# All projections ahead of the attention loop, rotated queries through DRAM, and all sum pieces of the down weight beside gate and up

### What does this kernel compute?

```python
def reference(x, wq, wk, wv, wo, w_gate, w_up, w_down):
    xn = _layernorm(x)
    return x + attn(xn, wq, wk, wv, wo) + ffn(xn, w_gate, w_up, w_down)

def attn(x, wq, wk, wv, wo):            # 32 heads of 64, 8 key/value heads, causal
    q, k = rope(x @ wq), rope(x @ wk)
    v = x @ wv
    weight = softmax(causal(q @ k.T / sqrt(64)))
    return (weight @ v) @ wo

def qlinear(x, w):                      # x to int8 by row, w to -1, 0, 1
    ws = mean(abs(w)) + 1e-5
    wq = clip(round(w / ws), -1, 1)
    xs = max(abs(x), axis=-1) / 127 + 1e-5
    xq = clip(round(x / xs), -128, 127)
    return (xq @ wq.T) * xs * ws

def ffn(x, w_gate, w_up, w_down):       # 2048 -> 8192 -> 2048
    return qlinear(silu(qlinear(x, w_gate)) * qlinear(x, w_up), w_down)
```

### What does the change do?

The attention part of the program is now three stages. In the first, 20 steps normalise and quantise the 16 tiles, project keys, values and the first quarter of the queries and transpose them, with eight single PSUM banks in turn. In the second, the other 48 query projections run one weight quarter at a time; every fourth rotation is DVE's, the others are POOL's; 48 pieces of gate and up are summed beside them. The rotated, transposed queries of all 64 jobs are stored in DRAM and read back by tile. The third stage is the attention loop alone, on the old ring of three pairs, with 208 pieces of gate and up spread evenly over blocks 12 to 520, and six buffers for pieces instead of one for each engine. The output sums are copied by DVE to SBUF and scaled by POOL; ACT copies the shifts. All 128 pieces of the down weight are summed in the first 22 steps of gate and up, six to a step (five to a step in 16 steps before), and the ternary forms of down are made in the 41 steps after them (47 before). Cut to its core:

```diff
+Q_JOBS = [(i, p) for p in range(NP) for i in range(NT)]
+STEPS = NT + 4
...
+def rope_by_vector(r):
+    return r >= ROPE1 and r % 4 == 3
...
+NSLOT = 6
+P_PIECES = len(Q_JOBS) - NT
+A_FIRST = 12
+A_LAST = 520
+
...
+def piece_block(n):
+
+    return A_FIRST + (n - P_PIECES) * (A_LAST - A_FIRST) // (NPIECE - P_PIECES)
...
-NA = 16
+NA = 22
+ND = 6
...
+    wsl = tuple(at(65536 + 16384 * k, 16 * 512, BF16) for k in range(4))
...
+    xs = tuple(at(k, D, F32) for k in (163840, 172032, 114688, 122880))
...
+    wp = tuple(at(k, 1024, F32) for k in (163840, 167936, 172032, 176128, 184320, 106496))
...
             wait_free(t, key)
-            t.matmul(bank(key), msh[u % 2], identb[:].unsqueeze(1).broadcast_to([128, 4, 128]),
-                     start=True, stop=True).then_inc(filled(key))
+            rows = msh[u % 2].rearrange("p (h c) -> p h c", h=4)
+            for hh in range(4):
+                ins = t.matmul(bank(key)[:, hh * 128:(hh + 1) * 128], rows[:, hh], identb[:],
+                               start=True, stop=True)
+            ins.then_inc(filled(key))
...
             wait_read(t, ("exp", u, s))
             if s == 0 and u:
-                t.wait_ge(v_ao, u)
+                t.wait_ge(v_of, u)
...
+        for i in range(STEPS):
+            if i < NT:
+                if i == 0:
+                    t.wait_ge(d_w[0], 16)
+                job_seen(t, ("xt", i, 0))
+                job_seen(t, ("xt", i, 1))
+                project(("k", i), i, wsl[0])
+            if i + 1 < NT:
+                x_flip(i + 1)
+            if 0 <= i - 2 < NT:
+                if i == 2:
+                    t.wait_ge(d_w[1], 16)
+                project(("v", i - 2), i - 2, wsl[1])
+            if 0 <= i - 1 < NT:
+                rot_flip(("k", i - 1))
+            if i < NT:
+                xq_flip(i)
+            if i >= 4:
+                if i == 4:
+                    t.wait_ge(d_w[2], 16)
+                project(("q", i - 4, 0), i - 4, wsl[2])
+            if i >= 5:
+                rot_flip(("q", i - 5, 0))
...
+        for m in range(NT, len(Q_JOBS)):
+            i, p = Q_JOBS[m]
+            if i == 0:
+                t.wait_ge(d_w[2 + p], 16)
+            project(("q", i, p), i, wsl[(2 + p) % 4])
+            if m != NT + 1:
+                rot_flip(("q",) + Q_JOBS[m - 1 if m == NT else m - 2])
+        rot_flip(("q",) + Q_JOBS[-2])
+        rot_flip(("q",) + Q_JOBS[-1])
+
+        for b in range(8):
+            t.wait_ge(seen[b], len([key for key, n in JOB.items() if n % 8 == b]))
+        t.wait_ge(d_q[0], 16)
...
-                if b == v // NP:
-                    wait_read(t, ("kt", b))
+                if b == 0 and v % NP == 0:
+                    t.wait_ge(d_q[v // NP % 3], 16 * (v // NP // 3 + 1))
                 max_scores(v, b)
-            if s == 0 and u + 3 < NU:
-                if u == 0:
-                    t.wait_ge(d_wq[3], 16)
-                if p == 1:
-                    wait_read(t, ("xt", i + 1, 0))
-                    wait_read(t, ("xt", i + 1, 1))
-                queries(u + 3)
-            if s == side_step(u) and i + 1 < NT:
-                if p == 0:
-                    x_flip(i + 1)
-                elif p == 1:
-                    project(("k", i + 1), i + 1, wk, 512, 0)
...
 
-        def shift_evict(u):
-            key = ("sh", u)
-            wait_full(v, key)
-            v.tensor_mul(sh[u % 2], bank(key), bmask).then_inc(read(key))
-
-        def out_scale(u):
-            v.wait_ge(s_linv, u + 1)
+        def out_copy(u):
             if u >= 2:
-                v.wait_ge(d_aT[u % 2], 16 * (u // 2))
-            v.tensor_mul(ao[u % 2], pO[:], linv).then_inc(v_ao)
-
-        def absum(k):
-            v.wait_ge(d_pu, 16 * (k + 1))
-            v.reduce_sum(wsums[:, 128 + k:129 + k], wpu, axis=AXX, apply_absolute_value=True).then_inc(v_abs)
+                v.wait_ge(p_ao, u - 1)
+            v.wait_ge(t_av, ST0[u + 1])
+            v.tensor_copy(of[u % 2], pO[:]).then_inc(v_of)
+
+        def absum(n):
+            v.wait_ge(d_p[n % NSLOT], 16 * (n // NSLOT + 1))
+            v.reduce_sum(sums_of(n), wp[n % NSLOT], axis=AXX, apply_absolute_value=True).then_inc(v_abs)
...
+        for m in range(NT, len(Q_JOBS)):
+            r = ROPE["q", Q_JOBS[m][0], Q_JOBS[m][1]]
+            if rope_by_vector(r):
+                rope(r)
+            if m != NT + 1:
+                q_evict(m - 1 if m == NT else m - 2)
+            if not piece_by_scalar(m - NT):
+                absum(m - NT)
+            if m == len(Q_JOBS) - 1:
+                q_evict(m - 1)
+                q_evict(m)
...
             max_block(w, 0)
             shift_parts(w)
-            shift_evict(w)
         for st, (u, s) in enumerate(BLK):
-            i, p, n = u // NP, u % NP, n_max(u)
...
-            for w in shift_of(st):
-                shift_evict(w)
+            for n in pieces_at(st):
...
         for w in last_weighted(NB - 1):
...
+        for m in range(NT, len(Q_JOBS)):
+            rot_evict(("q",) + Q_JOBS[m])
+            if piece_by_scalar(m - NT):
+                absum(m - NT)
...
+        def q_store(m):
+            i, p = Q_JOBS[m]
+            job_seen(y, ("qt", i, p))
+            y.dma_start(qT_d.ap()[:, i * D + p * 512:i * D + (p + 1) * 512], qto[m % 2]).then_inc(d_qT[m % 2], 16)
+
+        def q_load(i):
+            y.wait_ge(d_qT[i % 2], 16 * ((i + 3 * NT) // 2 + 1))
+            if i >= 3:
+                wait_full(y, ("exp", NP * (i - 2) - 1, n_max(NP * (i - 2) - 1) - 1))
+            y.dma_start(qts[i % 3], qT_d.ap()[:, i * D:(i + 1) * D]).then_inc(d_q[i % 3], 16)
+
+        def piece_load(n):
+            if n >= NSLOT:
+                piece_seen(y, n - NSLOT)
+            y.dma_start(wp[n % NSLOT], pre_src(n)).then_inc(d_p[n % NSLOT], 16)
+
...
+        for m in range(NT, len(Q_JOBS)):
+            if m != NT + 1:
+                q_store(m - 1 if m == NT else m - 2)
+            if m >= 3 * NT + 8 and m % 2 == 0 and m < 3 * NT + 14:
+                q_load((m - 3 * NT - 8) // 2)
+            while loaded < m - NT + 4:
+                piece_load(loaded)
+                loaded += 1
...
+            if i + 2 < NT:
                 x_cast(i + 2)
-
+            if i < NT:
+                rope(ROPE["k", i])
+            if i >= 4:
+                rope(ROPE["q", i - 4, 0])
+            if i == NT - 1:
+                g.wait_ge(v_xq, NT)
+                w_load(3, wqs[:, :, 512:1024])
+            if i == NT:
+                job_done(g, ("k", NT - 1))
+                w_load(4, wqs[:, :, 1024:1536])
+            if i == STEPS - 1:
+                job_done(g, ("v", NT - 1))
+                w_load(5, wqs[:, :, 1536:2048])
+        for r in range(ROPE1, len(ROPE_KEY)):
+            if not rope_by_vector(r):
+                rope(r)
+
+        job_done(g, ("q",) + Q_JOBS[-1])
```

More of the change, by code:

```diff
@@ L124, in ring_uses, with rope_jobs, rope_slot, rope_before @@
         use("xt", 0, half)
[L125 to L135, removed]
+    for i in range(STEPS):
+        if i < NT:
+            use("k", i)
+        if i + 1 < NT:
+            for half in range(2):
+                use("xt", i + 1, half)
+        if 0 <= i - 2 < NT:
+            use("v", i - 2)
+        if 0 <= i - 1 < NT:
+            use("kt", i - 1)
+        if i < NT:
+            for half in range(2):
+                use("xq", i, half)
+        if i >= 4:
+            use("q", i - 4, 0)
+        if i >= 5:
+            use("qt", i - 5, 0)
+    for m in range(NT, len(Q_JOBS)):
+        use("q", *Q_JOBS[m])
+        use("qt", *Q_JOBS[m - 1 if m == NT else m - 2]) if m != NT + 1 else None
+    use("qt", *Q_JOBS[-2])
+    use("qt", *Q_JOBS[-1])
+    return n
+def rope_jobs():
+    r = []
+    for i in range(STEPS):
+        if i < NT:
+            r.append(("k", i))
+        if i >= 4:
+            r.append(("q", i - 4, 0))
+    return r + [("q",) + job for job in Q_JOBS[NT:]]
+JOB = projection_jobs()
+ROPE_KEY = rope_jobs()
+ROPE = {key: r for r, key in enumerate(ROPE_KEY)}
+ROPE1 = 2 * NT
+def rope_slot(r):
+    return r % 2 if r < ROPE1 else r % 4
+def rope_before(r):
+    if r < 2 or ROPE1 + 2 <= r < ROPE1 + 4:
+        return None
+    return r - 2 if r < ROPE1 + 2 else r - 4
+def rope_by_vector(r):
+    return r >= ROPE1 and r % 4 == 3
+def rope_count(r):
+    return sum(rope_by_vector(a) == rope_by_vector(r) for a in range(r + 1))
+def flip_of(key):
+    return ("kt", key[1]) if key[0] == "k" else ("qt", key[1], key[2])
+def ring_uses():
+    n = {}
+    def use(*key):
+        n[key] = len(n)
     for v in range(2):
@@ L164, in ring_uses, with piece_by_scalar, piece_count, pieces_at @@
     return n
[L167 to L175, removed]
-RING = ring_uses()
-ROPE = rope_uses()
-ROPE_KEY = {r: key for key, r in ROPE.items()}
+RING = ring_uses()
+NPIECE = 256
+NSLOT = 6
+P_PIECES = len(Q_JOBS) - NT
+A_FIRST = 12
+A_LAST = 520
+def piece_by_scalar(n):
+    return n % 2 == 0 if n < P_PIECES else (n * 7) % 13 < 7
```

(129 more changed lines are left out.)

514 lines of the change are left out of this document (204 added, 310 removed).

### What did one profiled run look like?

How to read it: one execution, slowest core, us unless ns; L and a number is a source line. 1 busy time by engine, 2 the same in 40 slices (tenths; PEclk the granted TensorE clock), 3 DMA queues, 4 the chain that set the end, 5 groups by cost and what they waited for, 6 DMA issues and landing times.

```text
span 4585.1 us, 61564 instructions; the slowest of 8 cores (4535.5 to 4585.1 us)
## 1 busy us (share of the span) xinstructions
PE 3967.4 (87%) x20886; PEld 1624.2 (35%) x20886; DVE 2801.5 (61%) x3008; ACT 1830.1 (40%) x2102; POOL 1108.9 (24%) x926
## 2 busy tenths in 40 slices
PE   2678887888888878999999999999999869798989
PEld 1222222222222223444444444444444324343434
DVE  1466766777767762245556888888788762535341
ACT  1245555565556552025664545554545310000000
POOL 2222222111111110001212223223322223544430
PEclk7788999999999999999999999999999989899999
DMA  9155544333332374867776666666666587887865
GB/s 151 54 155 165 157 130 132 118 116 105 105 101 87 104 166 148 266 196 229 230 225 182 208 202 200 215 203 208 204 195 212 166 263 241 250 257 240 256 204 183
DMA packets 368034, 829.31 MB, mean 181 GB/s; under 512 B 58450, under 2 KB 218484, under 8 KB 347124
## 3 DMA queue, kind: packets, MB, share of 16 engines
q1 hardware_dynamic: 282580, 607.24, 44.0%
q0 software_dynamic: 66720, 184.57, 13.4%
q10 hardware_dynamic: 18432, 33.56, 2.3%
HBM read 699.43 MB, written 146.82 MB: 185 GB/s over the span
## 4 chain that ended last, share of the span: by engine, by line
PE 43%; DVE 17%; DMA 16%; DVEq 8%; issue 8%; ACT 4%; POOL 2%; ACTq 1%; POOLq 0%; SPq 0%
PE pair L757 12%; PE pair L666 12%; PE pair L493 5%; DMA arena<-wuT 4%; PE pair L646 4%; DMA wdq_s<-arena 3%; DVE mx L835 3%; PE pair L560 2%; DVE arena L1011 2%; DMA arena<-h_s 2%; DMA arena<-wdT 2%; PE pair L546 2%; DMA y<-arena 2%; DMA arena<-wgT 2%; PE pair L564 1%
## 5 line engine op out<-in xcount | busy, mean ns | idle before, releaser
L666 PE MATMUL pair<-arena 128*128 128x512 f16 x7168 | 1570.1, 381 | 74.6 <-ACT arena L1307 38.2
L666 PEld LDWEIGHTS pair<-arena 128*128 128x128 f16 x7168 | 700.3, 98 | 943.9 <-issue 119.9
L757 PE MATMUL pair<-arena 128*128 128x512 fp8e4 x3584 | 803.6, 387 | 110.7 <-DVE arena L1141 36.8
L1266 ACT ACTIVATE arena<-arena,zerov,wsinv 128x1024 int16<-128x1024 f32 x384 | 466.5, 1234 | 719.9 <-PE pair L666 283.4
L1214 ACT ACTIVATE arena<-pair 128x1024 bf16<-128x1024 f32 x544 | 550.5, 1021 | 357.3 <-PE pair L550 356.1
L835 DVE TENSOR_REDUCE mx<-pair 128x2 f32<-128x1024 f32 x384 | 466.8, 1223 | 152.1 <-PE pair L518 146.4
L757 PEld LDWEIGHTS pair<-arena 128*128 128x128 f16 x3584 | 353.7, 99 | 560.4 <-issue 157.9
L1623 POOL TENSOR_TENSOR arena<-arena 128x1024 f32<-128x1024 f32 x96 | 252.6, 2631 | 780.1 <-DVE arena L1023 780.1
L493 PE MATMUL pair<-arena 128*128 128x512 bf16 x1536 | 376.7, 402 | 70.1 <-DVE arena L824 30.1
L1023 DVE TENSOR_TENSOR arena<-pair,arena 128x1024 f32<-128x1024 f32 x192 | 234.4, 1221 | 279.5 <-PE pair L666 226.1
L1568 POOL TENSOR_TENSOR arena<-arena 128x512 f32<-128x512 f32 x80 | 102.0, 1275 | 1133.5 <-ACT arena L1203 1122.2
(11 more groups left out here) (130 smaller groups left out, 4207.9 us busy)
## 6 DMA issues: line engine op xcount, KB each, us to landing
arena<-wgT SPq DMA_DIRECT2D x256, 512.0 KB, 4.2
arena<-wuT SPq DMA_DIRECT2D x256, 512.0 KB, 5.2
arena<-wdT SPq DMA_DIRECT2D x256, 512.0 KB, 5.3
arena<-wdq_s SPq DMA_DIRECT2D x112, 1024.0 KB, 7.1
h_s<-arena POOLq DMA_DIRECT2D x128, 512.0 KB, 5.6
arena<-h_s POOLq DMA_DIRECT2D x128, 512.0 KB, 7.6
arena<-x SPq DMA_DIRECT2D x32, 1024.0 KB, 6.9
y<-arena SPq DMA_DIRECT2D x16, 1024.0 KB, 9.3
```

Source lines behind the costliest of these rows:

```text
L666: ins = t.matmul(dst[:, e * 512:(e + 1) * 512], w[:, c * 128:(c + 1) * 128], x[:, c * 1024 + e * 512:c * 1024 + (e + 1) * 512], start=firs ...
L757: ins = t.matmul(dst[:, e * 512:(e + 1) * 512], h[:, cc * 256 + e * 128:cc * 256 + (e + 1) * 128], wdb[m % 3][:, c * 512:(c + 1) * 512], s ...
L1266: return s.activation(out, src, AF.Identity, bias=zerov[:], scale=scale)
```

### How fast was the old version?

| | before |
|---|---|
| time, median of 3 runs (lowest, highest) | 4599.73 us (4592.03, 5045.95) |
| span of the profiled execution, slowest core | 4585.1 us |
| the same execution, all cores | 4535.5 to 4585.1 us |
| granted PE clock, median of each die | 0.946, 0.947 |
| PE busy | 3967.4 us (87%) |
| DVE busy | 2801.5 us (61%) |
| ACT busy | 1830.1 us (40%) |
| POOL busy | 1108.9 us (24%) |
| output projection, first and last start | 1770.7, 2002.0 us |
| gate and up, 3000 to 3300 us: PE, DVE, ACT busy | 290.22, 248.94, 150.80 us |
| gate and up, 2200 to 2350 us: PE, DVE, ACT busy | 144.28, 86.04, 91.26 us |

### Faster or slower?

Faster: a run takes 3.1% less time than it did.

The kernel takes 4456.52 us where the kernel before took 4595.88 us (medians of all four executions of each). In some executions of these kernels one die, or both, ran at a lower granted clock and took longer; the ratios leave these out. The ratio is 0.9685, with a 95% interval of 0.9653 to 0.9717, so the new kernel is faster by 3.1%. The profiled execution has a span of 4461.0 us (4585.1 before), its cores 4357.4 to 4461.0.

A forecast was written before the change was run, and what follows sets the result against it. No engine is full before the output projection; in the new loop DVE sets the pace. Projections 550, loop 1035 and first units 25 us start it at about 1610, 160 earlier; less 10 given back, -150: 4450 us, range 4340 to 4590.

The forecast's parts named there:

- the gain ahead of the output projection: Ahead of the output projection: it begins at about 1610 us instead of 1770.7, 160 earlier.
- the loss behind it: Behind the output projection's start, in gate and up: 10 us given back.
- The projections as stages of their own: Ahead of the loop: matmuls and transposes, 448 us of PE, run nearly back to back with eight banks, 550 us in all.
- The loop at 1.9 us a block: Attention loop: 1.9 us a block, 1035 us for 544 blocks, and 25 us more for the short first units.
- the unit's tail: Attention loop, on DVE: the tail of a unit, spread over its blocks, takes 0.3 us a block.
- the short first units: Start of the attention loop: short units that nothing fills now add 25 us.
- DVE as the pace: Attention loop: DVE sets the pace with maxima, pieces, tail and waits, 1.9 us a block.
- Waits for one-buffered transfers: Kernel before, ahead of the output projection: DVE and ACT sit 152.2 and 208.8 us before weight sums, delaying maxima and exponentials.
- Gate and up give back 10 us: Gate and up: 48 more sum pieces on ACT, busy for 61%, and down forms in fewer steps cost 10 us.
- The rival, a ring of three pairs that needs 2.4 us a block, and 4720 us: Attention loop: three PSUM pairs limit a block, loop 1305 us, stage 1880, kernel about 4720; 0.10 for slower.

### Why was the prediction right, and where it was not?

The prediction said 4450 us, 150 less than before, and the kernel takes 4456.52. That the total is so near is luck: the gain ahead of the output projection was forecast as 160 us and is 197.5, the loss behind it was forecast as 10 and is 68, and the two errors cancel in large part.

- **The main cause.** The attention part ends 197.5 us earlier, and two things together do it: the projections no longer run inside the attention loop, and the weight pieces no longer arrive late. With all sums and loads of pieces left out of both kernels ahead of the output projection, the new one is still 123 us ahead (the output projection begins at 1496.7 us instead of 1619.8). The pieces cost 149 us in the kernel before and 74 in the new one, which is the rest. Of the 123 us, 81 are 15 tiles of projections at 29.7 us instead of 35.1, and 42 are the start, where the old kernel had its first block at 126 us with one tile projected. The small rearrangements that came with the projections (copies moved to other engines, rotations on DVE) weren't told apart from them.
- **How the two depend on each other.** With two piece buffers and bunched pieces, and all else as in the new kernel, the output projection began at 1711.8 us: 57 us ahead of the kernel before, and 141 behind the new one. So a piece costs 0.49 us in the old loop, 0.84 in the new one with few buffers and 0.29 with six buffers and an even spread. Six buffers in the old loop weren't tried, so what the buffers would have given without the new stages is open; leaving the pieces out there altogether, work and waits, gave 149 us.
- **The projections as stages of their own.** Forecast: 45 us until the first key weights, 300 for the first stage, 205 for the second, 550 in sum. Measured: 38, 285 and 199, 18 more until the first block, and the loop begins at 541 us. The step holds. PE does 365.0 + 64.5 us of projection matmuls and transposes in 485 us.
- **The loop at 1.9 us a block.** Forecast: DVE sets the pace, and 1.22 us for a maximum, 0.23 for pieces, 0.3 for the unit's tail and 0.15 for waits make 1.9, with 25 us on top for the short first units, 1060 us in all. Measured: 1030 us, 1.89 a block with the first units in it. The size is nearly right, and its terms are not. Maxima take 1.21 us (657.6 us over 544 blocks). The pieces take 0.21; that term was worked out wrongly, as 96 times 1.21 us over 544 blocks is 0.21. All else on DVE adds about 0.1 to its busy time. DVE is busy for 821 of 1028 us and idle for 207, or 0.38 a block. So too little waiting was offset by too long a tail. The first units were sized too small: the tiles from 7 to 14 take 1.81 us a block, and tiles 0 to 6 take 59 us more than that rate.
- **DVE as the pace.** This holds in part. Of the 162 us that PE is idle in the loop, 122 end with DVE's maxima; of DVE's 207 idle us, 167 end with PE's scores. With the sums left out DVE was busy for 98 us less and ACT for 109, and the loop became 64 us shorter, where a full DVE would have made it 98. So the two hand over to each other, and work on either delays the loop by part of its length.
- **Waits for one-buffered transfers.** The prediction read the 152 and 209 us ahead of the sums as what made maxima and exponentials late. In the new loop this is shown: with two buffers and bunched pieces DVE and ACT waited 140 us for transfers, PE waited 57 us instead of 9 for ACT's exponentials, the output projection began 141 us later, and the kernel was not shown to be faster than the one before (0.9946, interval 0.9853 to 1.0039). In the old loop these waits cost much less than their length: waits of 361 us and sums of 335 us cost 149 us together.
- **Gate and up give back 10 us.** This step failed: the term was mis-sized, and it is 68 us. The prediction argued from ACT's busy share of 61% that 48 more pieces had room, and put no more than 10 us on them and the denser forms together. With 80 pieces in 16 steps and forms in 47 steps, as before, and the 48 pieces left out, gate and up took 1640.6 us instead of 1700.2; with the 48 pieces back in the attention loop, 1628.1. The loss has two parts. The first 22 steps are 20.5 us longer than before (589.6 against 569.1), and PE's wait in them for the copies that stand behind ACT's sums went from 23.6 to 43.9 us; with four pieces to a step they took 553.4 us and the wait was 17.0. The 40 steps from step 23 on are 1.0 us longer each (26.4 against 25.4), because 64 jobs of forms in 41 steps make more steps with two jobs: with 41 steps of forms they took 26.1 to 26.4 us in four kernels, with 47 steps 25.3 to 25.4 in four. The step after two jobs took 27.6 us and one after a single job 24.7. DVE waited 58.8 us, not 32.5, for the buffer of forms to be stored.
- **The rival, a ring of three pairs that needs 2.4 us a block, and 4720 us.** It didn't come: the ring carries a block in 1.89 us, and in 1.77 without sums. With two bunched buffers the blocks take 2.1 us.

So one part of the change, moving 48 pieces of down out of the loop, costs more than it saves. Putting them back, with six buffers and an even spread, made the loop 25 us longer and gate and up 72 shorter; the median core's span fell from 4433.1 to 4380.3 us. The pieces' share of the gain holds this part too: of the 74 us, about 25 are the 48 pieces that left the loop, by what they cost when put back, and the other 50 are that a piece is cheaper with the buffers, the spread and the place beside the projections.

### What carries over to other kernels?

Look for idle time ahead of a small side job on an engine that works in order, with a DMA as the releaser. What it costs depends on what else fills the time: in the new loop 140 us of such waits cost 127 us, while in the old one, with projections between the blocks, 361 us of waits and 335 us of sums cost 149 together. So when filling work is moved out of a loop, give the side jobs left in it several buffers and an even place in the schedule at the same time; without them most of the gain was gone here. A busy share of 61% doesn't say that there is room: look at which wait ends last in the step, and at what stands directly ahead of that instruction on its engine.

### What was not expected of the hardware?

- The granted clock of TensorE is lower where it waits more. It is 0.98 in the stretch of the new loop and 0.92 in the same loop with two bunched buffers, with the same matmuls; in the kernel before it is 0.92, and 0.97 without sums. In these stretches the clock is only ever at 2.4 or at 1.2 GHz: at the lower level for 38 of 1028 us in the new loop and for 182 of 1155 with two bunched buffers. The Trainium skill, in "TensorE: Matmul & The Clock Gate", section What's actually happening, says that "the default state is throttled, and activity releases the throttle"; the direction agrees here. So a wait can cost more than its own length: of the 127 us by which the loop grew, 46 are matmuls that are busy longer (912.37 against 865.87 us) and 81 are time in which PE is idle.
- Four sums of 1.05 us in every step were free (24.8 us a step). With six, the even steps took 28.1 us and the odd ones 24.8 still, so 4.2 us more of ACT's work in two steps cost 3.3 us. Five were free in one kernel (24.9) and cost 2.6 us in another (27.4).
- Waits of 140 us in sum on DVE and ACT made the loop 127 us longer, nearly the whole sum, though the waits of two engines could have overlapped. 46 of the 127 us are the lower clock's longer matmuls.
